# Audio tower on one core: token weights turned by TensorE, part of the guard on POOL, half a convolution left in its bank, a new order

**Profiler page.** How to read it: one execution, slowest core, us unless ns; L and a number is a source line. 1 busy time by engine, 2 the same in 40 slices (tenths; PEclk the granted TensorE clock), 3 DMA queues, 4 the chain that set the end, 5 groups by cost and what they waited for, 6 DMA issues and landing times.

```text
span 339.5 us, 5358 instructions
## 1 busy us (share of the span) xinstructions
PE 299.6 (88%) x1786; PEld 194.3 (57%) x1786; DVE 213.9 (63%) x817; ACT 156.0 (46%) x365; POOL 111.4 (33%) x133
## 2 busy tenths in 40 slices
PE   8978778787797999659899999988999999998994
PEld 5865445453654785327585557534655675655661
DVE  0165365897989758999653596799724853845222
ACT  2522336214125302322548663385887224669671
POOL 2151102341764513344412022553420331462222
PEclk9999788979979589996959999999999999999999
DMA  8970000000300000000000000000000000000000
GB/s 261 385 282 4 0 0 0 2 1 2 90 1 3 1 2 0 1 0 2 1 0 3 0 0 2 0 3 0 22 2 1 1 2 22 2 0 0 24 1 24
DMA packets 3404, 9.72 MB, mean 29 GB/s; under 512 B 600, under 2 KB 2108, under 8 KB 3120
## 3 DMA queue, kind: packets, MB, share of 16 engines
q1 hardware_dynamic: 2800, 8.61, 7.2%
q10 hardware_dynamic: 576, 0.77, 0.8%
HBM read 8.63 MB, written 0.74 MB: 28 GB/s over the span
## 4 chain that ended last, share of the span: by engine, by line
PE 54%; DVE 27%; issue 9%; POOL 6%; ACT 3%; POOLq 0%; DVEq 0%; ACTq 0%
PE PS L713 10%; PE PS L730 8%; PE PS L445 5%; PE PS L421 4%; POOL roots L1337 4%; PE PS L628 3%; DVE stats L948 3%; PE PS L615 3%; PE PS L458 2%; PE PS L691 2%; PE PS L508 2%; PE PS L427 2%; DVE probs L1095 2%; PE PS L518 2%; DVE u L1164 2%
## 5 line engine op out<-in xcount | busy, mean ns | idle before, releaser
L909 ACT ACTIVATE hid_room<-PS,b1f 128x363 f32<-128x363 f32 x128 | 62.7, 566 | 40.4 <-PE PS L713 27.0
L1337 POOL TENSOR_TENSOR roots<-roots,mhalf 121x6 f32<-121x6 f32 x24 | 35.0, 1458 | 86.4 <-DVE roots L963 61.2
L713 PE MATMUL PS<-x5T,w1s 128*128 128x364 f32 x256 | 56.1, 355 | 2.3 <-ACT hid_room L909 1.6
L713 PEld LDWEIGHTS PS<-x5T,w1s 128*128 128x128 f32 x256 | 41.7, 193 | 18.6 <-issue 9.1
L1433 POOL TENSOR_TENSOR pack<-pack 128x363 f32<-128x363 f32 x28 | 23.6, 844 | 68.8 <-DVE pack L1285 68.8
L730 PE MATMUL PS<-hid_room,pack 128*64 128x363 f32 x256 | 45.3, 478 | 0.0
L1285 DVE SCALAR_TENSOR_TENSOR pack<-PS,pack,gate_room 128x363 f32<-128x363 f32 x32 | 19.0, 592 | 32.9 <-PE PS L730 29.6
L730 PEld LDWEIGHTS PS<-hid_room,pack 128*64 128x64 f32 x256 | 16.3, 136 | 17.9 <-issue 13.7
L445 PE MATMUL PS<-xT,pack 128*64 128x182 f32 x180 | 18.8, 373 | 3.1 <-DVE res L1106 3.1
L445 PEld LDWEIGHTS PS<-xT,pack 128*64 128x64 f32 x180 | 14.8, 159 | 7.3 <-DVE res L1106 3.7
L615 PE MATMUL PS<-u 128*121 128x363 f32 (+2 forms) x72 | 15.9, 372 | 0.3 <-DVE u L1164 0.2
(11 more groups left out here) (242 smaller groups left out, 564.6 us busy)
## 6 DMA issues: line engine op xcount, KB each, us to landing
pack<-in_pack SPq DMA_DIRECT2D x1, 2036.0 KB, 13.4
pack<-in_pack SPq DMA_DIRECT2D x1, 1556.0 KB, 17.1
xnat<-in_x_nat SPq DMA_DIRECT2D x3, 336.0 KB
xT<-in_x_T SPq DMA_DIRECT2D x4, 189.0 KB, 5.8
pack<-in_pack SPq DMA_DIRECT2D x1, 703.0 KB, 9.0
out_dram<-outb SPq DMA_DIRECT2D x4, 168.0 KB
pack<-in_pack SPq DMA_DIRECT2D x1, 609.0 KB, 7.2
pack<-in_pack SPq DMA_DIRECT2D x2, 256.0 KB, 3.9
```

The source lines that it names most:

```text
L713: last = mm(PS[bank][:, 0:TW], w1s[:, part, e, 128 * c:128 * (c + 1)], x5T[pair % 2][:, h, :], start=(part == 0), stop=(part == 1))
L909: act(hid[:, e % 2, h, c, :], PS[UP_BANKS[HC * UNITS * pair + k]][:, 0:TT], ACT.Gelu, bias=b1f[:, HC * e + c:HC * e + c + 1]).then_inc(ac[ ...
L1337: P.tensor_tensor(s["rstd"][:, :], s["ve"][:, :], mhalf[0:TP, :], ALU.pow).then_inc(ln_rs[n], 1)
```

**Old kernel.**

- median of 3 runs: 342.73 us (341.5 to 344.0)
- the profiled execution: 341.34 us, its span 339.5 us
- TensorE matmul busy: 299.6 us (88%)
- VectorE busy: 213.9 us (63%)
- ScalarE busy: 156.0 us (46%)
- POOL busy: 111.4 us (33%)
- chain that ended last: PE 54%, DVE 27%, issue 9%, POOL 6%, ACT 3%
- fill matmuls (line 383): 42, 13.3 us busy, 459 ns each
- POOL additions of 128x363 (line 1433): 28, 844 ns each

**Task.**

```python
h = _L0_tok_ref(x, ...)                    # dot / sqrt(sliding sum of squares)
h = h + _L0_attn_ref(_layernorm(h), ...)   # softmax over the queries
h = h + _L0_ffn_ref(_layernorm(h), ...)    # tokens chosen by a router weight
h = h + _L1_attn_ref(_layernorm(h), ...)   # linear attention, a scan over tokens
h = h + _L1_ffn_ref(_layernorm(h), ...)    # 8 experts, the best 2 of each token

# _L0_ffn_ref: half of the tokens pass the feed-forward, scaled by their weight
weights = (jnp.einsum('bsd,do->bso', x, wr) + br)[..., 0]
_, idx = jax.lax.top_k(weights, k)
sel_idx = idx[:, :kk]
h = jax.nn.gelu(jnp.einsum('bkd,dh->bkh', sel, w1) + b1)
y = (jnp.einsum('bkh,hd->bkd', h, w2) + b2) * w_sel[..., None]
processed = jnp.zeros_like(x).at[batch_idx, sel_idx].set(y)

# _L1_attn_ref: the state is divided by its own sum at every step
x_t = X_DECAY * x_state + x_update
x_t = x_t / jnp.maximum(jnp.sum(jnp.abs(x_t), axis=-1, keepdims=True), L1_EPS)
```

**Patch.** Four things change. The weight of each token, which stands on every partition as a row, was brought into a column by a product with the identity and a sum on VectorE, tile by tile; now six transposes of one row each on TensorE (in up0) do it, and VectorE copies the result out of the bank. Two of the seven operations of the guard go to POOL. ScalarE copies only the even half of the convolution out of its bank, and VectorE reads the odd half in the bank. The list of stages is a new one: it has 21 fill stages where there were 14 (63 matmuls for 42), four of them behind X0.0 where there were two, and the matmuls ahead of the first stage are three for four.

```diff
 ORDER = """
-    A0.sq S.band A0.conv0a A0.conv0b A0.conv1a A0.conv1b A0.win A0.combine S.k0 A1.sq A1.conv0a A0.norm0 A1.conv0b
...
-    A3.conv0a B1.norm5 B1.twice6 B0.ex B0.gate B1.x5 B1.split A3.conv0b A3.conv1a A2.norm2 B0.gT A3.conv1b B1.t5
-    B0.gA B1.logits B0.gB B0.gC B1.ex X0.0 B1.gate S.j1 A3.win A3.combine A3.norm0 X0.1 B1.gT S.j3 B1.gA X0.2 B1.gB
...
+    A0.sq A0.conv0a A0.conv0b A0.conv1a A0.conv1b A0.win S.band A1.sq A1.conv0a A0.combine A0.norm0 A0.k1 A1.conv0b
+    A1.conv1a A1.conv1b S.w0 A0.t1 S.w1 S.k1 A0.proj A1.win A0.sc0 A0.sc1 A0.sc2 A1.combine A1.norm0 A0.exp A1.k1
+    A0.values S.k2 S.k3 S.k4 S.w2 A1.t1 A1.proj A0.pv S.k5 A1.sc0 A1.sc1 A1.sc2 S.k6 A0.v S.b0 S.b1 S.b2 A1.exp
+    A1.values A1.pv A0.norm1 A0.t2 S.b3 A0.router A1.v A0.up0 A0.up1 A1.norm1 A1.t2 S.k8 A0.ffn_down A0.rank S.w3
+    A1.router S.k9 S.k10 A1.up0 A1.up1 A1.rank A0.fback A0.norm2 A2.sq A1.ffn_down A1.fback A1.k3 A1.norm2 A2.conv0a
...
+    A3.conv0b A3.conv1a B0.gB B0.gC B1.gT A3.conv1b B1.gA B1.gB A2.norm2 X0.0 A3.win A3.combine B1.gC X0.1 B2.t3
+    X0.2 A3.norm0 B2.dx0 S.j0 Z0.0 B2.dx1 S.j2 A3.k1 X0.3 Y0.0 B2.usum A3.t1 X0.4 A3.proj Y0.1 Z0.1 X0.5 A3.sc0
...
+    A3.ffn_down B2.split B2.k5 Y0.7 Z0.7 A3.fback B2.t5 B2.logits A3.norm2 X1.0 X1.1 XF0 X1.2 X1.3 Y1.0 B2.ex Z1.0
...
@@ TensorE, ffn_up
-                for h in range(G):
-                    if c == 0:
-                        te.wait_ge(ve_s["wB"], G * pair + h + 1)
-                    else:
+                if c == 0:
+                    te.wait_ge(ve_s["wB"], G * pair + G)
+                    te.nop(nofuse=True)
+                    for h in range(G):
+                        for i in range(NT):
+                            w = min(TP, T - TP * i)
+                            last = nc.tensor.transpose(a_bank(pair)[1][0:w, tile_q(h, i):tile_q(h, i) + 1],
+                                                       AL[AHEAD[pair]]["wB"][0:1, h, TP * i:TP * i + w], ident[0:1, 0:1])
+                    last.then_inc(pe["wc"], 1)
+                for h in range(G):
+                    if c == 0 and h == 1:
+                        te.wait_ge(ve_s["wcol"], 2 * pair + 2)
+                    if c == 1:
                         te.wait_ge(ac["hT"], HC * G * pair + h + 1)
                     to_hidden(fw1, AL[AHEAD[pair]]["x2T"], h, c, a_bank(pair)[h]).then_inc(pe["f1"], 1)
@@ TensorE, set_up and the start
+                    if ORDER.index("S." + part) > ORDER.index("A0.t1"):
+                        te.wait_ge(wqk_set, 1)
                     fill(PS[7], 3)
...
-            for _ in range(4):
+            for _ in range(3):
                 mm(PS[7][:, 0:Q * D], ones_in[:, 0:128], ones_in, start=True, stop=True)
@@ ScalarE, conv
-                act(AL[AHEAD[pair]]["ab"], a_bank(pair)[0][:, 0:2 * HALF], ACT.Copy).then_inc(ac["ab"], 1)
+                act(AL[AHEAD[pair]]["ab"], a_bank(pair)[0][:, 0:HALF], ACT.Copy).then_inc(ac["ab"], 1)
@@ VectorE, conv_even_and_odd
-                V.tensor_tensor(a["cs"][:, 1:TT:2], a["ab"][:, 1:HALF], a["ab"][:, HALF:HALF + TT // 2], ALU.add).then_inc(ve_s["cs"], 1)
-                V.tensor_tensor(a["cs"][:, 0:TT:2], a["ab"][:, 0:HALF], a["ab"][:, HALF:2 * HALF], ALU.add).then_inc(ve_s["cs"], 1)
+                V.tensor_tensor(a["cs"][:, 1:TT:2], a["ab"][:, 1:HALF], a_bank(pair)[0][:, HALF:HALF + TT // 2], ALU.add).then_inc(ve_s["cs"], 1)
+                V.tensor_tensor(a["cs"][:, 0:TT:2], a["ab"][:, 0:HALF], a_bank(pair)[0][:, HALF:2 * HALF], ALU.add).then_inc(ve_s["cs"], 1)
@@ VectorE, a new stage at A.up0, and rank_tokens
+            def token_weights(pair):
+                wcol, bank = AL[AHEAD[pair]]["wcol"], a_bank(pair)[1]
+                dv.wait_ge(pe["wc"], pair + 1)
+                V.tensor_copy(wcol[:, 0:Q - G], bank[0:TP, 0:Q - G]).then_inc(ve_s["wcol"], 1)
+                V.tensor_copy(wcol[0:T - TP * (NT - 1), Q - G:Q], bank[0:T - TP * (NT - 1), Q - G:Q]).then_inc(ve_s["wcol"], 1)
...
                 dv.wait_ge(ve_s["wB"], G * pair + G)
-                for h in range(G):
-                    for i in range(NT):
-                        w = min(TP, T - TP * i)
-                        last = V.tensor_tensor_reduce(out=ranks[:, tile_q(h, i), 0:w], in0=wB[:, h, TP * i:TP * i + w],
-                                                      in1=ident[0:TP, 0:w], scale=1.0, scalar=0.0, op0=ALU.mult,
-                                                      op1=ALU.add, accum_out=wcol[:, tile_q(h, i):tile_q(h, i) + 1])
-                last.then_inc(ve_s["wcol"], 1)
-                dv.wait_ge(ve_s["wcol"], pair + 1)
+                dv.wait_ge(ve_s["wcol"], 2 * pair + 2)
@@ VectorE, usum (the other operations stay, with their waits renumbered)
-                V.tensor_scalar(ub[:, :], us[:, :], DECAY * 1e12, 1.0, ALU.mult, ALU.min).then_inc(ve_s["den"], 1)
-                V.tensor_scalar(grow[:, :], seen[:, 3:TT + 3], 0.0, DECAY * 1e12, ALU.is_equal, ALU.mult)
+                dv.wait_ge(po["ub"], 2 * pair + 1)
                 V.scalar_tensor_tensor(ub[:, :], seen[:, 4:TT + 4], 0.0, ub[:, :], ALU.is_gt, ALU.add).then_inc(ve_s["den"], 1)
+                dv.wait_ge(po["ub"], 2 * pair + 2)
                 V.tensor_tensor_scan(grown[:, 1:TT + 1], grow[:, :], ub[:, :], 0.0, ALU.mult, ALU.add).then_inc(ve_s["den"], 1)
@@ POOL, a new stage at B.usum
+            def usum(pair):
+                gp.wait_ge(ac["us"], pair + 1)
+                if pair:
+                    gp.wait_ge(ve_s["den"], 4 * pair - 1)
+                gp.nop(nofuse=True)
+                P.tensor_scalar(ub[:, :], us[:, :], DECAY * 1e12, 1.0, ALU.mult, ALU.min).then_inc(po["ub"], 1)
+                gp.wait_ge(ve_s["den"], 4 * pair + 1)
+                gp.nop(nofuse=True)
+                P.tensor_scalar(grow[:, :], seen[:, 3:TT + 3], 0.0, DECAY * 1e12, ALU.is_equal, ALU.mult).then_inc(po["ub"], 1)
```

More of the change, by code:

```diff
@@ L88 @@
-    A3.conv0a B1.norm5 B1.twice6 B0.ex B0.gate B1.x5 B1.split A3.conv0b A3.conv1a A2.norm2 B0.gT A3.conv1b B1.t5
-    B0.gA B1.logits B0.gB B0.gC B1.ex X0.0 B1.gate S.j1 A3.win A3.combine A3.norm0 X0.1 B1.gT S.j3 B1.gA X0.2 B1.gB
-    Y0.0 B1.gC X0.3 B2.t3 Z0.0 X0.4 B2.dx0 B2.dx1 X0.5 A3.t1 B2.usum Y0.1 A3.proj X0.6 A3.sc0 X0.7 Z0.1 B2.denoms
-    X0.8 A3.sc1 B2.carry0 Y0.2 A3.sc2 A3.exp B2.carry1 B2.gram0 B2.gram1 A3.values Z0.2 B2.linear B2.norm4 A3.pv
-    X0.9 A3.v B2.t4 Y0.3 B2.dy0 B2.dy1 Z0.3 X0.10 A3.norm1 B2.embed Z0.4 Y0.4 B2.eback A3.t2 X0.11 A3.router
@@ new lines @@
+    A1.conv1a A1.conv1b S.w0 A0.t1 S.w1 S.k1 A0.proj A1.win A0.sc0 A0.sc1 A0.sc2 A1.combine A1.norm0 A0.exp A1.k1
+    A0.values S.k2 S.k3 S.k4 S.w2 A1.t1 A1.proj A0.pv S.k5 A1.sc0 A1.sc1 A1.sc2 S.k6 A0.v S.b0 S.b1 S.b2 A1.exp
+    A1.values A1.pv A0.norm1 A0.t2 S.b3 A0.router A1.v A0.up0 A0.up1 A1.norm1 A1.t2 S.k8 A0.ffn_down A0.rank S.w3
+    A1.router S.k9 S.k10 A1.up0 A1.up1 A1.rank A0.fback A0.norm2 A2.sq A1.ffn_down A1.fback A1.k3 A1.norm2 A2.conv0a
+    B0.t3 B0.dx0 B0.dx1 B0.usum S.w4 S.w5 A2.conv0b A2.conv1a A2.conv1b B0.denoms B1.t3 B0.carry0 A2.win B0.carry1
@@ new lines @@
+    S.w6 A2.combine A2.norm0 B0.gram0 B1.dx0 B1.dx1 B1.usum A2.k1 A2.t1 A2.proj S.w7 B0.gram1 A2.sc0 B1.denoms
+    A2.sc1 B1.carry0 B1.carry1 A2.sc2 A2.exp B0.linear B1.gram0 B0.norm4 B1.gram1 A2.values B1.linear B1.norm4 B1.k4
+    B0.t4 B0.dy0 A2.pv B1.t4 B0.dy1 A2.v B0.embed B0.eback B1.dy0 B1.dy1 A3.sq A2.norm1 A2.k2 B0.norm5 B1.embed
+    A2.t2 B0.twice6 B0.x5 B0.split B0.k5 B1.eback A2.router B0.t5 B0.logits A2.up0 A2.up1 B1.norm5 B0.ex B1.twice6
+    A2.rank B1.x5 B1.split B1.k5 B0.gate A2.ffn_down B1.t5 A2.fback B1.logits B0.gT A3.conv0a B0.gA B1.ex B1.gate
@@ new lines @@
+    A3.conv0b A3.conv1a B0.gB B0.gC B1.gT A3.conv1b B1.gA B1.gB A2.norm2 X0.0 A3.win A3.combine B1.gC X0.1 B2.t3
+    X0.2 A3.norm0 B2.dx0 S.j0 Z0.0 B2.dx1 S.j2 A3.k1 X0.3 Y0.0 B2.usum A3.t1 X0.4 A3.proj Y0.1 Z0.1 X0.5 A3.sc0
+    B2.denoms X0.6 A3.sc1 B2.carry0 B2.carry1 X0.7 A3.sc2 Z0.2 X0.8 Y0.2 B2.gram0 A3.exp B2.gram1 A3.values
+    B2.linear X0.9 A3.pv Z0.3 B2.norm4 Y0.3 A3.v Z0.4 X0.10 B2.t4 Y0.4 B2.dy0 X0.11 A3.norm1 B2.dy1 A3.t2 X0.12
+    B2.embed A3.router B2.eback Z0.5 X0.13 Y0.5 X0.14 A3.up0 Y0.6 B2.norm5 B2.twice6 A3.up1 Z0.6 B2.x5 X0.15 A3.rank
@@ new lines @@
+    A3.ffn_down B2.split B2.k5 Y0.7 Z0.7 A3.fback B2.t5 B2.logits A3.norm2 X1.0 X1.1 XF0 X1.2 X1.3 Y1.0 B2.ex Z1.0
+    X1.4 X1.5 Y1.1 B2.gate X1.6 Z1.1 X1.7 B2.gT Z1.2 Y1.2 B2.gA B2.gB X1.8 B2.gC Y1.3 Z1.3 Z1.4 B3.t3 X1.9 B3.dx0
+    B3.dx1 Y1.4 B3.usum X1.10 X1.11 X1.12 X1.13 Y1.5 B3.denoms Z1.5 X1.14 B3.carry0 B3.carry1 X1.15 Z1.6 Y1.6
+    B3.gram0 B3.gram1 B3.linear Z1.7 X2.0 Y1.7 X2.1 X2.2 B3.norm4 B3.t4 X2.3 XF1 B3.dy0 B3.dy1 Z2.0 Y2.0 B3.embed
+    X2.4 B3.eback Z2.1 B3.norm5 Z2.2 Y2.1 X2.5 X2.6 X2.7 Y2.2 X2.8 X2.9 B3.twice6 B3.x5 B3.split X2.10 Z2.3 Z2.4
@@ L102 @@
+    Y2.3 X2.11 B3.t5 Y2.4 B3.logits X2.12 X2.13 Z2.5 Y2.5 B3.ex X2.14 B3.gate Z2.6 Z2.7 Y2.6 X2.15 X3.0 X3.1 B3.gT
```

(26 more changed lines are left out.)

**Effect.** New time over old: 1.079, so slower.

| | before | after |
|---|---|---|
| median of 4 runs | 343.06 us (341.5 to 344.0) | 369.67 us (367.7 to 373.2) |
| ratio | | 1.079 (95% interval 1.070 to 1.089) |
| profiled execution, its span | 341.34, 339.5 us | 367.72, 365.9 us |
| TensorE busy, not busy | 299.6, 39.9 us | 316.7, 49.2 us |
| VectorE busy | 213.9 us | 208.7 us |

The kernel became 26.6 us slower, though VectorE was relieved of 5.2 us.

What follows compares the result with a forecast made beforehand. Up to about 170 us a chain of dependent steps, VectorE most loaded, was taken to bound the kernel, then full TensorE. Gains of 7.2 us against 2.2 lost, some won back, net 5.5: 337.2 us, likely 331.5 to 343.5.

Steps and rivals of the forecast that it cites:

- The experts run with TensorE full: Behind about 170 us TensorE is full (20.00 of 20 us, clock 1.00), so the change pays mostly in the first half.
- The new list: Two of seven added warming sets come after the experts begin, where TensorE is full: 2.2 us lost, some won back.
- The fills: Seven more sets of three warming matmuls at 459 ns: 9.6 us of TensorE, most in idle time.
- The guard: Two operations leave VectorE for POOL, nearer 0.7 us each there, partly hidden, 0.3 us a pair counted; 1 us won.
- Masked sums, copy and warming: Gains: sums 1.7 us (pair 0), 2 (pair 2), 1 (pairs 1, 3); halved copy and bank reads 1; one warming product less 0.5.
- The strongest way to the other side: Experts begin later and up0 waits for router rows and copies, so the full TensorE half ends late, at 347 us.
- The wait of up0 for the copies: In the feed-forward, up0 now waits for both router rows and the copies; part of the 347 us case, no separate size.

**Why the prediction was wrong.**

The forecast was 337.2 us, 5.5 us faster; measured were 369.7 us, 26.6 us slower. The main cause is the new list of stages: with the code of before it alone takes 361.1 us for 341.7, and the changed kernel loses 16.7 us in the one stretch of pair 2 into which the list moves other work. The second is the guard on POOL: with its two operations back on VectorE the changed kernel takes 360.4 us for 369.7. Undone one after the other: the list's first part 6.8 us (348.4 for 341.7), the order behind it 7.4 (355.8), the fills added there 5.3 (361.1), the rest of the new code -0.7 (360.4), the guard 9.3 (369.7); together 28 us, the distance of 369.7 from the 341.7 of the kernel before beside four of these runs. Taken from each kernel's ratio to the kernel before beside it, the pieces are 7.6, 4.9, 7.2, -1.9 and 9.4 us, so each is known to some 2 us.

In another sequence the shares differ. Under the old list the new code without the guard on POOL takes 361.7 us, 20 us more than the code of before, and with it 373.7; so putting the old list back would not have won the time back. The list and this code are each enough for some 20 us, and cost no more together (360.4). Both lengthen the same stretches, some of which run beside other work: from the router weights to the added feed-forward the four pairs together took 45.5 us before, 62.7 with the list alone, 61.0 with the new code alone, guard on POOL, and 61.1 with both. That this is why they do not add up is likely, and was not tried.

- *"The experts run with TensorE full, so the change pays mostly where it shortens the first half."* TensorE's busy share was right, and what it stands for was wrong. The end hangs on the strand of pairs 2 and 3, threaded between the experts: from the scaling of pair 3's convolution to the end it took 162.1 to 168.0 us in six kernels with the code of before, whatever came early or late (173.5 with the new code under the old list). With the first experts put ahead of pair 3's convolution they began 9.0 us earlier, the convolution was scaled 5.0 us later, and the kernel took 369.9 us for 361.1.
- *The new list: counted with 2.2 us lost for two sets of fills among the experts, nothing else.* This is the step that failed most. I read the list for its fills and not for what it puts ahead of each stage of the strand that ends last. Pair 2's way from its softmax values to its router weights grew from 14.5 to 31.2 us, because pair 0's last norms and its x5 (the input of the experts) now stand ahead of the router on VectorE, and more of the linear attention ahead of it on TensorE; it was 30.5 us with the new list and the code of before. With the old list back behind the first sums of the linear attention it was 14.5 us again and the kernel 12.7 us faster (348.4 for 361.1). The Trainium skill, "PSUM — Partial Sum Buffer", section "Engine vs sequencer instructions", says that the queues of ScalarE, VectorE and GpSimd are strictly first in, first out; the trace agrees, pair 2's router matmuls being done at 160.9 us and their addition on VectorE starting at 164.8, behind pair 0's x5 and pair 1's statistics.
- *The fills: 9.6 us of TensorE, most in idle time, some of it won back by a higher clock before 170 us.* They took 21.3 us for 13.3, 8.0 more. (Two sets of three at the 459 ns of one are 2.75 us, where the sum had 2.2, a small slip.) The granted clock over the first 170 us did not rise, it fell from 0.91 to 0.87 (0.88 with the list alone). Five sets of the seven cost 5.3 us of time: with them left out the kernel with the new list took 355.8 us for 361.1. In a stretch where TensorE waits for data there is idle time, but a fill stands in its queue like any other work, and some of them wait themselves (3.6 us for pair 1's feed-forward in the changed kernel).
- *The guard: 1 us won, at 0.7 us for each operation on POOL.* The operations took 2.02 and 1.46 us and run one behind the other on POOL, so VectorE idled 8.3 us in the four guards, and these took 24.2 us together for 15.2 with the two operations on VectorE and all else as changed. These 9.1 us are about the 9.3 by which that kernel is faster. The first operation outlasted the scan behind which it was to hide (2.05 us for 0.92 at pair 0). My estimate came from a two-input addition of the same size (0.84 us), another kind of operation. Under the old list the price was 12.0 us. VectorE's busy time gained nothing: 208.7 us, for 208.1 with the operations back on it.
- *Masked sums, copy and warming: 1.7 + 2 + 1 us for the sums, 1 for the copy, 0.5 for the warming.* The sums became eight copies of 0.15 to 0.16 us, and the first convolution matmul began at 5.44 us for 5.82. But VectorE was 5.2 us less busy, not 6.5 + 3.3 = 9.8, and under the new list all of it together is worth 0.7 us. Under the old list the same code, with the guard on VectorE, takes 361.7 us for 341.7. A likely reason is the round trip that the turned weights bring: TensorE's second up matmul waits for VectorE's copies, which are short but stand behind another pair's norm; with the new code under the old list it waited 7.5 us in all, 8.2 with the guard on VectorE. The turned weights were not run alone, nor were the half copy and the warming, so the cause of these 20 us stays open.
- *"The strongest way to the other side": experts that begin later, 347 us.* The side was right, the size a seventh of the loss (347 less 343.1 is 3.9 of 26.6 us), and the reason was not: that the experts begin later (193.7 us for 170.1) goes with the loss, but does not make it. The wait of up0 for the copies, named with it, was 1.2 us of TensorE's waiting in the changed kernel, and 7.5 under the old list.

What stays open beside that: which moves in the first part of the list cost its 6 us. Pair 0's feed-forward end put ahead of pair 1's ranking won nothing (362.7 us for 361.1). How much of each loss is the lower granted clock, and whether the waits of TensorE bring it, was not separated.

**What to carry to other kernels.**

Where one list orders every engine, find the strand whose last stage ends the kernel, and for each stage of it look at what the new list puts ahead on each engine; starting other work earlier at that strand's cost loses time, even on a TensorE that looks full behind it. A result that goes from one in-order engine to another and back is priced by what stands ahead of it in the other's queue, not by the length of the operation. Before an operation is moved to another engine, its own kind must be timed there, and two that are moved together run one behind the other. Two changes that each lose time may lose it in the same place: run each alone and both together before one of them is called the cause.

**What the runs showed of the hardware.**

POOL's tensor-scalar operations on 128x363 elements took 2.02 us (multiply, minimum) and 1.46 us (equal, multiply), while its addition of two tensors of that size took 0.85 us in the same kernel; on VectorE the same two took 0.42 and 0.39 us. Two VectorE operations of the guard that run beside POOL's work grew too: the one that compares and adds took 0.84 us on average, for 0.53 in the same kernel with the two operations on VectorE (0.66 in the kernel before), and the second scan 1.08 for 0.91. Six transposes on TensorE, each of one row into a single output column, took 0.76 to 0.79 us for three pairs and 1.32 for the fourth, so they are not free. Twelve matmuls of the attention took 1.85 us at a granted clock of 1.00 and 3.49 at 0.50.
